# Attention reordered, token tables in two bytes, and first weights loaded in halves in a four-layer graph and expert kernel

### What is the reference?

```python
x = x + gnn0(layernorm(x))    # relu(segment_sum((x @ W)[src] * edge_weight, dst))
x = x + ffn0(layernorm(x))    # attention, then experts:
#   q, k, v = (layernorm(x) * g + b) @ wq, wk, wv            8 heads of 64
#   p = softmax(q k^T * 64 ** -0.5, axis=-1); x += (p v) @ wo
#   probs = softmax(x2 @ wr); top 2 of 64 experts, capacity C = 2 * (1250 * 2 // 64) = 78
#   position of a token in its expert by cumsum; x += sum of gate * expert(x2)
x = x + gnn1(layernorm(x))    # mean over neighbours, two products, relu, normalized over nodes
x = x + ffn1(layernorm(x))    # top 2 of 8 experts, no capacity
```

### Which lines change?

At the start, the first weights come in two halves, after the first and the second pair of rows, and the first two products are done in halves; ScalarE does more roots ahead of its copies. In attention TensorE's order becomes scores, values, then all transposes; the groups are given to other banks and engines, and the first maximum of a step is taken over two banks and then the third. The token tables get two-byte rows and columns: a token's number is split into its partition and its tile, each with its own columns (so twice as many), and ScalarE makes the first, VectorE the second, before the positions are known in the first router. Semaphores of the row statistics are shared between the stages, which changes names and counts only.

```diff
+            w0 = A.L0_gnn_W.rearrange("(k p) n -> p k n", k=KD)
             for i in range(PAIRS):
                 sp.dma_start(T.x[0:120, 2 * i:2 * i + 2], x_rows[0:120, 2 * i:2 * i + 2]).then_inc(S.x_loaded[i], 16)
-                if i == 0:
-                    sp.dma_start(T.w_a, A.L0_gnn_W.rearrange("(k p) n -> p k n", k=KD)).then_inc(S.w0_loaded, 16)
+                if i < 2:
+                    sp.dma_start(T.w_a[:, 2 * i:2 * i + 2], w0[:, 2 * i:2 * i + 2]).then_inc(S.w0_loaded[i], 16)
...
             roots(0)
             turned(0)
             roots(1)
+            turned(1)
             product_row(0)
-            turned(1)
             roots(2)
             product_row(1)
             roots(3)
-            product_row(2)
             roots(4)
             act.preload_act_table(ACT.Copy)
+            product_row(2)
             turned(2)
...
+            def part(t, ks):
+                for k in ks:
+                    last = pe.matmul(T.ps[:P, t % 2, :], T.feats[:, k, t * P:(t + 1) * P], T.w_a[:, k, :],
+                                     start=(k == 0), stop=(k == KD - 1))
+                return last
...
+            pe.wait_ge(S.w0_loaded[0], 16)
+            pe.wait_ge(S.tiles_copied, 2)
+            part(0, (0, 1))
+            part(1, (0, 1))
+            pe.wait_ge(S.w0_loaded[1], 16)
+            part(0, (2, 3)).then_inc(S.z_done, 1)
             turn(1)
-            product(1)
+            part(1, (2, 3)).then_inc(S.z_done, 1)
...
+def place_in_rows(dve, T, rows, row, ready):
+
+    dve.tensor_tensor(T.place_rows[:], T.row_iota[:, 0:rows].unsqueeze(1).to_broadcast([P, NT * TOP, rows]),
+                      row[:].rearrange("p t j -> p (t j)").unsqueeze(2).to_broadcast([P, NT * TOP, rows]),
+                      ALU.is_equal).then_inc(ready, 1)
+
+
+def place_tiles(dve, T, place, columns):
+
     for j in range(TOP):
-        last = dve.tensor_tensor(T.place_columns[:, j], T.place[:, j],
-                                 T.token[:].unsqueeze(2).to_broadcast([P, NT, columns]), ALU.mult)
-    last.then_inc(ready, 1)
+        last = dve.tensor_tensor(T.place_columns[:, j, :, 1, :], place[:, j, :, 0:columns],
+                                 T.tile_iota[:].unsqueeze(2).to_broadcast([P, NT, columns]), ALU.mult)
+    return last
+
+
+def place_partitions(act, T, place, columns, ready):
+
+    for j in range(TOP):
+        act.activation(T.place_columns[:, j, :, 0, :], place[:, j, :, 0:columns], ACT.Copy, scale=T.token[:, 0:1])\
+           .then_inc(ready, 1)
 
 
 def make_table(pe, T, bank, rows, columns):
 
     for t in range(NT):
         for j in range(TOP):
-            last = pe.matmul(T.ps[:rows, bank, 0:columns], T.place_rows[:, t * TOP + j, :], T.place_columns[:, j, t, :],
+            last = pe.matmul(T.ps[:rows, bank, 0:2 * columns], T.place_rows[:, t * TOP + j, :],
+                             T.place_columns[:, j, t].rearrange("p a c -> p (a c)"),
                              start=(t + j == 0), stop=(t == NT - 1 and j == TOP - 1))
     return last
+
+
+def token_ids(dve, link, T, bank, rows, columns):
+
+    link(dve.tensor_copy(T.ids_low[:rows, 0:columns], T.ps[:rows, bank, 0:columns]))
+    dve.scalar_tensor_tensor(out=T.ids[:rows, 0:columns], in0=T.ps[:rows, bank, columns:2 * columns], scalar=float(P),
+                             in1=T.ids_low[:rows, 0:columns], op0=ALU.mult, op1=ALU.add)
...
-    IN_SCORES = {2: 0, 4: 1, INVERSE: 2}
+    IN_SCORES = {1: 0, 2: 1, INVERSE: 2}
+    BY_ACT, BY_DVE = (2, 4), (0, 1, 3)
 
     def kept(n):
         return 0 <= n < len(steps)
 
     uses, act_order, dve_order = [], [], []
     for n in range(len(steps) + 2):
-        if kept(n - 1):
-            uses += [(0, n - 1)]
-            act_order += [(0, n - 1), (3, n - 1), (INVERSE, n - 1)]
         if kept(n - 2):
             uses += [(VALUES, n - 2)]
             dve_order += [(VALUES, n - 2)]
         if kept(n - 1):
-            uses += [(g, n - 1) for g in (1, 2, 3, 4, INVERSE)]
-            dve_order += [(1, n - 1), (2, n - 1), (4, n - 1)]
+            uses += [(g, n - 1) for g in (0, 1, 2, 3, 4, INVERSE)]
+            act_order += [(g, n - 1) for g in (*BY_ACT, INVERSE)]
+            dve_order += [(g, n - 1) for g in BY_DVE]
...
                 for c, (c0, width) in enumerate(CHUNKS):
                     if kept(n - 2):
-                        wait_emptied(pe, ((2, 4, INVERSE)[c], n - 2))
+                        wait_emptied(pe, ((1, 2, INVERSE)[c], n - 2))
                     for h in range(2):
                         b = DH * h
                         last = pe.matmul(T.ps[:P, 3 * h + c, 0:width], T.qt[b:b + DH, m, t * P:(t + 1) * P],
                                          T.kt[b:b + DH, m, c0:c0 + width], start=True, stop=True)
-                        if c == len(CHUNKS) - 1:
+                        if c == len(CHUNKS) - 2 and h == 0 or c == len(CHUNKS) - 1:
                             last.then_inc(S.scores_done, 1)
 
-            def take_bank(use):
-                if use[0] in IN_SCORES:
-                    pe.wait_ge(S.exp_done, 2 * min(use[1] + 1, len(steps) - 1) + 1)
-                elif spare_place[use] >= 2:
-                    wait_emptied(pe, spare[spare_place[use] - 2])
-
             def turn(n, g):
-                take_bank((g, n))
-                pe.wait_ge(S.exp_done, 2 * n + (1 if g < 2 else 2))
                 for i, (h, t) in enumerate(TURNS_OF[g]):
                     last = pe.transpose(T.ps[:P, bank_of((g, n)), i * P:(i + 1) * P],
                                         T.probs[2 * (n % 2) + h][:, t * P:(t + 1) * P], T.ident[:P, :P])
                 last.then_inc(S.bank_filled, 1)
 
-            def turn_inverse(n):
-                take_bank((INVERSE, n))
+            def turns(n):
+
+                if not kept(n + 1):
+                    pe.wait_ge(S.exp_done, 2 * n + 2)
+                turn(n, 0)
                 pe.wait_ge(S.inverse_ready, n + 1)
+                if kept(n + 1):
+                    pe.wait_ge(S.exp_done, 2 * (n + 1) + 1)
+                turn(n, 1)
+                turn(n, 2)
+                if kept(n - 1):
+                    wait_emptied(pe, (VALUES, n - 1))
+                turn(n, 3)
+                wait_emptied(pe, (0, n))
+                turn(n, 4)
                 pe.transpose(T.ps[:, bank_of((INVERSE, n)), 0:P],
                              T.inverse_rows[:, n % 2, :], T.ident[:P, :P])\
                   .then_inc(S.bank_filled, 1)
 
             def values(n):
                 m, _ = steps[n]
-                take_bank((VALUES, n))
-                wait_emptied(pe, (3, n))
-                wait_emptied(pe, (4, n))
+                wait_emptied(pe, (BY_DVE[-1], n))
+                wait_emptied(pe, (BY_ACT[-1], n))
                 for k in range(NT):
                     for h in range(2):
                         b = DH * h
@@ -889,14 +918,10 @@
                     scores(n)
                 if n == 0:
                     keep_busy(pe, T, 6, 18)
-                if kept(n - 1):
-                    turn(n - 1, 0)
                 if kept(n - 2):
                     values(n - 2)
                 if kept(n - 1):
-                    for g in (1, 2, 3, 4):
-                        turn(n - 1, g)
-                    turn_inverse(n - 1)
+                    turns(n - 1)
 
...
-                    empty_turned(act, copy, n - 1, 0, S.act_emptied)
                 if kept(n):
                     exponentials(n, 0)
                     exponentials(n, 1)
                 if kept(n - 1):
-                    empty_turned(act, copy, n - 1, 3, S.act_emptied)
+                    for g in BY_ACT:
+                        empty_turned(act, copy, n - 1, g, S.act_emptied)
                     empty_inverse(n - 1)
...
-            def maximum(n, h):
-                slot = 2 * (n % 2) + h
-                dve.wait_ge(S.scores_done, 2 * n + h + 1)
-                link(dve.tensor_reduce(T.row_max[:, slot:slot + 1], T.ps[:P, 3 * h:3 * h + 3, 0:CW], AX.XY, ALU.max))
+            def first_maximum(n):
+
+                slot = 2 * (n % 2)
+                dve.wait_ge(S.scores_done, 3 * n + 1)
+                dve.tensor_reduce(T.row_max[:, slot:slot + 1], T.ps[:P, 0:2, 0:CW], AX.XY, ALU.max)
+                dve.wait_ge(S.scores_done, 3 * n + 2)
+                link(dve.tensor_reduce(T.last_max[:, n % 2:n % 2 + 1], T.ps[:P, 2, 0:CW], AX.X, ALU.max))
+                dve.tensor_scalar(T.neg_max[:, slot:slot + 1], T.last_max[:, n % 2:n % 2 + 1], T.row_max[:, slot:slot + 1],
+                                  -SCALE, ALU.max, ALU.mult).then_inc(S.max_ready, 1)
+
+            def second_maximum(n):
+                slot = 2 * (n % 2) + 1
+                dve.wait_ge(S.scores_done, 3 * n + 3)
+                link(dve.tensor_reduce(T.row_max[:, slot:slot + 1], T.ps[:P, 3:6, 0:CW], AX.XY, ALU.max))
                 dve.tensor_scalar(T.neg_max[:, slot:slot + 1], T.row_max[:, slot:slot + 1], -SCALE, None, ALU.mult)\
```

(106 more changed lines are left out.)

### What does the profiler show before the change?

How to read it: one execution, slowest core, us unless ns; L and a number is a source line. 1 busy time by engine, 2 the same in 40 slices (tenths; PEclk the granted TensorE clock), 3 DMA queues, 4 the chain that set the end, 5 groups by cost and what they waited for, 6 DMA issues and landing times. The chain is left out here.

```text
span 1496.1 us, 24506 instructions
## 1 busy us (share of the span) xinstructions
PE 1414.7 (95%) x7979; PEld 914.2 (61%) x7980; DVE 745.7 (50%) x1549; ACT 461.9 (31%) x1149; POOL 224.8 (15%) x355
## 2 busy tenths in 40 slices
PE   8999999999999999999998999999899999889968
PEld 4688854455477777777555666666445555646642
DVE  6899965661277777776572222222250012533421
ACT  3599930111155555554011111111340012201111
POOL 1133310000000000000213222222420000002225
PEclk9999999999999999999999999999999999789999
DMA  5000000020000000000428999999620000813326
GB/s 152 29 0 0 0 1 0 6 79 0 28 2 2 1 2 2 2 2 11 149 69 253 315 318 328 311 315 315 181 67 0 0 0 0 297 47 117 122 93 190
DMA packets 94059, 142.38 MB, mean 95 GB/s; under 512 B 13285, under 2 KB 50555, under 8 KB 93863
## 3 DMA queue, kind: packets, MB, share of 16 engines
q1 hardware_dynamic: 69297, 97.52, 21.3%
q0 software_dynamic: 14976, 26.81, 6.5%
q10 hardware_dynamic: 9718, 17.12, 3.4%
HBM read 115.09 MB, written 26.29 MB: 94 GB/s over the span
## 5 line engine op out<-in xcount | busy, mean ns | idle before, releaser
L949 DVE TENSOR_REDUCE b_row_max<-ps 125x1 f32<-125x1251 f32 x80 | 116.5, 1456 | 60.3 <-PE ps L848 60.3
L1202 PEld LDWEIGHTS ps<-b_r 128*128 128x128 f32 x1024 | 124.2, 192 | 33.8 <-issue 32.4
L1202 PE MATMUL ps<-b_r 128*128 128x78 f32 x1024 | 122.3, 273 | 1.1 <-DVE b_r L1264 1.1
L1211 PE MATMUL ps<-b_r 128*78 128x512 f32 x256 | 120.3, 593 | 0.0
L576 PE MATMUL ps<-b_r 125*125 125x160 f32 x660 | 118.3, 315 | 0.0
L498 ACT ACTIVATE b_r<-b_r 125x125 f32<-125x125 f32 x330 | 107.6, 389 | 9.3 <-DVE b_r L393 4.9
L1248 ACT ACTIVATE b_r<-ps,b_r 128x78 f32<-128x78 f32 x128 | 34.6, 322 | 229.9 <-PE ps L1202 229.9
L848 PE MATMUL ps<-b_r 64*125 64x417 f32 (+1 forms) x480 | 95.2, 526 | 3.1 <-DVE ps L969 1.2
L882 PE MATMUL ps<-b_r 125*64 125x125 f32 x1600 | 94.7, 272 | 1.1 <-DVE b_r L909 1.1
L1106 POOL TENSOR_TENSOR b_x<-b_x,b_r 125x512 f32<-125x512 f32 x10 | 12.7, 1267 | 544.0 <-DVE b_r L1052 544.0
L576 PEld LDWEIGHTS ps<-b_r 125*125 125x125 f32 x660 | 92.0, 187 | 1.0
(11 more groups left out here) (260 smaller groups left out, 2221.7 us busy)
## 6 DMA issues: line engine op xcount, KB each, us to landing
b_r<-L_ffn_w SPq DMA_DIRECT2D x128, 512.0 KB, 9.7
y<-b_r ACTq DMA_DIRECT2D x64, 156.0 KB
b_r<-L_ffn_W SPq DMA_DIRECT2D x2, 4096.0 KB, 20.0
y<-b_r ACTq DMA_DIRECT2D x24, 256.0 KB, 2.4
rows<-b_r SPq DMA_DIRECT2D x2, 2400.0 KB
b_x<-x SPq DMA_DIRECT2D x5, 480.0 KB
out<-b_x SPq DMA_DIRECT2D x10, 240.0 KB
y<-b_r SPq DMA_DIRECT2D x1, 2048.0 KB, 11.3
```

The source lines that it names most:

```text
L949: link(dve.tensor_reduce(T.row_max[:, slot:slot + 1], T.ps[:P, 3 * h:3 * h + 3, 0:CW], AX.XY, ALU.max))
L1202: last = pe.matmul(T.ps[:, 2 + r % 2, f * CAP:(f + 1) * CAP], T.ew1[r % WS][:, k, f * 128:(f + 1) * 128], T.ex_t[:, r % 2, k, :], start=(k ...
L1211: last = pe.matmul(T.ps[:CAP, 4 + r % 2, :], T.eh[:, r % 2, f, :], T.ew2[r % WS][:, f, :], start=(f == 0), stop=(f == FK - 1))
```

### How long did it take before?

| | before |
|---|---|
| median of 3 runs | 1501.26 us |
| the profiled execution | 1498.17 us, span 1496.1 us, granted clock 0.981 |
| PE / PEld busy | 1414.7 us (95%) / 914.2 us (61%) |
| DVE / ACT / POOL busy | 745.7 / 461.9 / 224.8 us |
| L949, row maxima of attention | 80, 1456 ns each |
| L674, columns times token numbers, first router | 1.56 us for both |
| stretch 400 to 706 us (attention) | PE 299.73, DVE 224.50, ACT 162.75 us busy |
| stretch 706 to 792 us (output product, first router) | PE 79.69, DVE 49.13 us busy |

### Faster or slower?

Run time went down by 1.5%.

The changed kernel takes 1476.78 us (median of 5 runs, 1472.91 to 1486.91) against 1498.12 us for the kernel before in the same series (5 runs): a ratio of 0.9847, 95% interval 0.9823 to 0.9872, or 21.3 us less.

What follows compares the result with a forecast made beforehand. The prediction took TensorE to bound every stage the change touches. It summed 16 (attention) + 2 (start) + 1.4 (first router) + 1.5 (second router), some 21 us, to 1480 us, with 1470 to 1491 us holding it 8 times in 10.

Steps and rivals of the forecast that it cites:

- Attention, 16 us forecast: Attention: emptying score banks earlier and dropping the lone transpose group saves 0.42 us a step, about 16 us over 39 steps.
- Three losses in a step: Attention step: 0.23 us wait before scores, 0.34 us wait before the second chunk, some 0.17 us for four lone transposes.
- The lone group: Attention, between scores and values: four transposes take 0.63 us, some 0.17 us more than in a longer run.
- The second wait: Attention, before the second score chunk: 0.34 us, of which matmuls in flight hide perhaps two thirds.
- The split maximum just fits: Attention: first exponentials come about 0.9 us earlier, ending near 4.75 us, before the second transpose group at about 4.9 us.
- The second router, 1.5 us forecast: Second router's token table: 20 two-byte passes replace 40 fp32 ones, given as 3.01 us; gain about 1.5 us.
- The first router, 1.4 us forecast: First router: the columns' products, 1.56 us between row test and table, move into an existing wait; about 1.4 us.
- The start, 2 us forecast: Start: VectorE idles 4.90 us for the second pair of rows; weight halves give back some 2 us, earlier roots keep it.

### Why was the prediction right in sum and wrong in its parts?

The time was forecast at 1480 us and came to 1476.78 us. That the forecast of some 21 us was met is luck in part: three sizes that were too large (attention, the first router, the start) stood beside one that was far too small (the second router's table).

**The main cause.** TensorE bounds attention, and its step shrank from 7.38 to 7.08 us: over 39 steps 39 x 0.30 = 11.7 us, about what the traces show for that stage (10.8 us after, 12.5 us with the new attention alone). With the new attention alone the kernel took 1486.94 us against 1500.55 us. The second cause is the token table of the second router, 6.0 us between the traces before and after: with the two-byte tables alone the kernel took 1486.47 us against 1500.55 us. The two single gains, 13.6 and 14.1 us, add up to more than the 21.3 us of the whole; with intervals of about 6 us to either side of each, that excess is not settled.

**Attention, 16 us forecast, about 12 us measured.** The mechanism was right, the size was not. Three losses in a step were to go: 0.23 us of a wait for the score banks, a third of a second such wait of 0.34 us, and 0.17 us for a lone group of four transposes between scores and values. They add up to 0.51 us; the forecast put down 0.42 us without saying why. The timeline before, the end of a step:

```profile
474.43 2.01 PE L863 MATMUL ps<-b_ident,b_r 125*125 125x125 f32 x16
...
476.27 0.27 PE L870 MATMUL ps<-b_ident,b_w_a 125*128 125x125 f32 x1
...
476.57 2.37 PE L848 MATMUL ps<-b_r 64*125 64x417 f32 x12
```

The lone group gave what was forecast: with all twenty transposes in one piece they took 2.29 us, where 4 + 16 took 0.63 + 1.84 = 2.47 us, so 0.18 us came. The two waits gave less. What stood between the start of the transposed inverse sums, behind the last transpose, and the scores went from 0.30 to 0.20 us, so 0.10 us came. The second wait was hidden altogether: it is gone, but the scores took 2.33 us before and 2.31 us after. Which of the new order, the new banks and the new engines removed the waits, no run takes apart.

**The split maximum just fits, as forecast.** The forecast had the first exponentials end near 4.75 us into a step and the second group of transposes begin at 4.9 us. In the trace they end 4.9 us in (467.57 to about 472.5), and the group begins some 0.15 us later, by an estimate from twenty transposes in 2.29 us. When the split alone is taken out of the changed kernel, TensorE waits for them, the step is 7.64 us and the kernel takes 1500.33 us, where the kernel before took 1500.55 us: attention loses what the tables win. So order, banks and split are one change: the order makes the exponentials urgent, the split makes them early enough. The split alone, put into the kernel before, left steady steps at 7.37 us, and saved time once, at the beginning of attention, where TensorE still waits for exponentials (1495.79 us against 1500.43 us).

**The second router, 1.5 us forecast, 6 to 8 us measured.** This is the step that failed most. The forecast knew only the first router's table, 3.01 us, and halved it. The weight loads of both tables, before and after:

```profile
782.05 2.87 PEld L683 LDWEIGHTS ps<-b_r 125*78 125x78 f32 x40 [1.54 <-DVE b_r L674]
1325.47 5.07 PEld L683 LDWEIGHTS ps<-b_r 125*128 125x128 f32 x40 [2.04 <-DVE b_r L674]
```

```profile
770.85 1.32 PEld L702 LDWEIGHTS ps<-b_r 125*78 125x78 bf16 x20
1315.67 0.59 PEld L702 LDWEIGHTS ps<-b_r 125*128 125x128 bf16 x20 [1.84 <-issue]
```

The second table's stationary side, the operand that is loaded as weights, has 128 columns and not 78. Its 40 fp32 passes kept the weight loads busy for 5.07 us; while the granted clock was 1.00, 32 of them took 3.50 us, 0.109 us each, against 2.87 us for 40 or 0.072 us each in the first router. 20 two-byte passes with 128 columns need 0.59 us of loads, 0.030 us each. The Trainium skill says in "TensorE: Matmul & The Clock Gate", section "LDWEIGHTS (loading the stationary operand)", that a weight load takes time by its columns and not by its rows; the trace agrees as to the columns, with 1.5 times the time for 1.64 times the columns, and the rows are 125 in both. The same page of the Trainium skill says, in "Weight-path perf modes — Fast Weight Load (FWL) and DoubleRow", that loads of 128 columns that are not fp32 can go faster; the 0.030 us agree with it. The first router's two-byte loads, of 78 columns, took 0.066 us each.

The granted clock adds to the difference. PEclk in the trace before, while the second table ran and behind it:

```profile
core 0: us, PE busy (x) PEld busy (x) DVE busy (x) ACT busy (x) POOL busy (x), PEclk, DMA share, GB/s
1325.50:1329.00 3.50, 3.50 (x32) 3.50 (x32) 0.72 (x5) 0.00 (x0) 0.00 (x0) 1.00 0.02 5
1330.50:1332.50 2.00, 2.00 (x11) 1.13 (x11) 0.19 (x1) 0.00 (x0) 0.00 (x0) 0.50 0.00 0
```

TensorE stood 1.55 us, then ran the table, and towards its end the granted clock fell from 1.00 to 0.50, that is from 2.4 to 1.2 GHz; ten transposes then took 2.27 us and not 1.23 us, and 26 filler matmuls 8.34 us and not 5.77 us as in the kernel with the tables alone. When the kernel before got eight more filler matmuls ahead of the table, and so no wait there, the table took 5.11 us and the clock fell in it nevertheless: so that wait is not needed for the fall. In another execution, with only the start changed, the clock was low from the start of the table and it took 8.18 us. Nor does the short table do away with the fall: in the trace after, the clock fell behind it, and the 26 filler matmuls took 7.46 us. From the start of the table to the second experts' first product it is 18.62 to 21.92 us in the five traces with the old tables, and 10.93 or 12.62 us in the three with the new ones. So the change is worth 6 to 11 us there, depending on the execution; what makes the clock fall is not shown.

**The first router, 1.4 us forecast, nothing kept.** The columns' products did move into a wait, and the table began 1.2 us earlier relative to the stage, the transposes behind it 1.5 us. In between, the shorter table left TensorE waiting 1.72 us for gate rows of VectorE. Then 16 filler matmuls ran at a mean granted clock of 0.68 and took 5.30 us against 3.61 us; the first experts' product began no earlier than before relative to the stage. The kernel with the tables alone shows the same (1.73 and 5.08 us). The forecast counted time taken off the way to the table as a pure saving and did not ask what TensorE would do instead.

**The start, 2 us forecast, almost none measured.** VectorE did get its rows 3 us earlier. TensorE sets the end of the stage, and it got a new wait for ScalarE's copy of the third pair, behind the last roots and a table load (2.52 us, and 1.72 us with the start alone). The next stage began 0.4 us earlier after the whole change and 1.1 us earlier with the start alone, and most of that 1.1 us was lost again to a wait for a weight load by DMA. With the start alone the kernel took 1500.21 us against 1500.55 us, with an interval from 4.8 us less to 2.6 us more.

### What carries over to other kernels?

When one engine's order is changed so that it needs a result sooner, look for what shortens the way to that result and make both changes together: here the new order without the earlier maximum made each step 0.26 us longer than before. Price a chain of short matmuls by the columns of its stationary side and its type, at the shape at hand and not at that of a sister stage. Where a stage's matmuls shrink, ask what the engine waits for next, whether the filler behind that wait then runs at half clock, and whether it stands in front of real work.

### What was not expected of the hardware?

The granted clock fell to 0.50 while TensorE was recorded as busy without a gap: in the second table of the kernel before with eight more filler matmuls ahead of it, where it was 1.00 over the table's first 3.3 us and 0.50 over the transposes behind it, with weight loads busy all through the table. A two-byte weight load of 78 columns took longer (0.066 us) than one of 128 columns (0.030 us); the two tables also differ in their moving columns, 128 and 56, and no run takes that apart. And executions of one kernel differ by stretches at half clock: the changed kernel's five lie between 1472.91 us (mean granted clock 0.981) and 1486.91 us (0.974).
